# A gather, scan and log loop: the running maximum on VectorE alone, and the ring in three blocks of 18 columns

## The chip, the cores and the metric

One Trainium2 chip, one core. The metric is the device time of one execution in microseconds (us), lower is better; of the kernel before three runs are known. The engines in the profile are PE (TensorE), DVE (VectorE), ACT (ScalarE), POOL (GpSimd) and SP (SyncE), which here only issues DMAs.

## The reference, cut to what matters

```python
def _sage_conv(x, src, dst, Wl, bl, Wr):
    agg = jax.ops.segment_max(x[src], dst, num_segments=x.shape[0])
    agg = jnp.where(jnp.isfinite(agg), agg, 0.0)
    return agg @ Wl + bl + x @ Wr

h = jnp.maximum(_layernorm(x, axis=-1), 0.0)           # 6250 nodes x 128
h = leaky_relu(_sage_conv(h, src, dst, Wl1, bl1, Wr1))  # 128 -> 256
h = leaky_relu(_sage_conv(h, src, dst, Wl2, bl2, Wr2))  # 256 -> 256
h = leaky_relu(_sage_conv(h, src, dst, Wl3, bl3, Wr3))  # 256 -> 128
return x + h                                            # 200,000 edges, sorted by dst
```

Three layers of a graph network. In each, every node takes the maximum, feature by feature, over the rows of its incoming edges' source nodes; two matrix products follow. All is float32.

## The kernel before, in words

The 200,000 edges are laid out as 128 partitions x 1563 columns: each partition holds a run of consecutive edges. For each column one **gather** on POOL (line 309, an indirect DMA) fetches 128 source rows into a column of `ring` in SBUF. The ring has 54 columns in nine blocks of six; 29 steps go through the 1563 columns, the last with 51. In the first layer a row has 128 floats, in the other two 256.

VectorE then makes a running maximum along the columns (line 547, one SCALAR_TENSOR_TENSOR per column): new = max(old + restart, gathered), where `restart` is 0 inside a node's run of edges and a very large negative number at its first edge. Each column needs the one ahead of it. In this kernel the running maximum lives in three PSUM banks (`scan_ps`, which the profile names mm_ps, carry_ps and back_ps); ScalarE copies it back over the gathered column, two columns at a time (`lift`, line 832). SP writes each finished block to HBM, into `running_max_log` (line 923). ScalarE also copies the next step's source indices of a block into `index_stage` (line 843), from which the gathers read them.

Who waits for whom: a gather into a block waits until that block's indices are staged (line 303) and its former content is logged (line 305); the scan waits until the block has landed (line 540), for a free PSUM bank (line 545) and for the column ahead (line 546); the log waits for the lift (line 922). These counts grow through the loop, so most waits compare against a register.

In the first layer VectorE also builds 0/1 matrices for each block (`make_hot`, lines 526 and 530) that TensorE sums into a histogram of the nodes' degrees. TensorE and ScalarE meanwhile work out x @ Wr (`own_turn`, `own_project`, `keep_turned`, `keep_own`), two tiles of 128 nodes a step, spread over the blocks.

At the end of a layer POOL waits for all logs (line 323), repairs one row per partition where a node's run crosses partitions (`patch`, lines 325 and 330), and gathers each node's last running maximum from the log (line 340, 50 gathers), behind which the products and the activation of that layer run. The next layer's gathers begin when its table is stored.

Of the kernel before, what the change touches and what calls it, by code (L numbers as in the profile page):

```python
# [5 lines left out]
ALU = mybir.AluOpType  # L6
# [7 lines left out]
P = 128  # L14
LANE_BITS = 7
BLOCKS = 9
BLOCK_COLS = 6
# [3 lines left out]
BANKS = 3  # L21
STEP_PAIRS = RING_COLS // 2
BLOCK_PAIRS = BLOCK_COLS // 2
PRIMED = BANKS
# [9 lines left out]
def gnn_program(nc, x, src, dst, weights, out):  # L34
# [14 lines left out]
    SCANS = COLS + 1  # L49
    LAST_PAIRS = -(-LAST // 2)  # L50
    LIFTS = (STEPS - 1) * STEP_PAIRS + LAST_PAIRS
    STAGED = STEPS * BLOCKS
    assert STEP_PAIRS % BANKS == 0 and BLOCK_COLS % 2 == 0
    assert TILES % 2 == 0 and PAIRS % STORES == 0 and TILES < LAST
# [7 lines left out]

    def pairs_before(b, last):

        return min(b * BLOCK_PAIRS, LAST_PAIRS) if last else b * BLOCK_PAIRS

# [8 lines left out]
    with ExitStack() as ctx:  # L75
# [22 lines left out]
        src_t = sb("src_t", [P, STEPS * RING_COLS], I32)  # L98
        dst_t = sb("dst_t", [P, COLS], I32)
        restart = sb("restart", [P, COLS])  # L100
        dst_lane = sb("dst_lane", [P, COLS], BF16)
        dst_tile = sb("dst_tile", [P, COLS], BF16)
        index_stage = sb("index_stage", [P, BLOCKS, BLOCK_COLS], I32)
# [50 lines left out]
        scan_ps = [mm_ps[2], carry_ps, back_ps]  # L154
# [10 lines left out]
        index_staged, gathers_open = sem("index_staged"), sem("gathers_open")  # L165
        landed = [sem(f"landed{b}") for b in range(BLOCKS)]
        scan_done = sem("scan_done")
        logged = [sem(f"logged{b}") for b in range(BLOCKS)]
        lifted = sem("lifted")
        hot_ready, hot_used = sem("hot_ready"), [sem(f"hot_used{b}") for b in range(BLOCKS)]  # L170
# [57 lines left out]
        def _(pool):  # L228
# [62 lines left out]
            for l, (w, _n) in enumerate(shapes):  # L291
# [7 lines left out]
                def gather(i, first, last):  # L299
                    for b in used_blocks(last):  # L300


                        pool.wait_ge(index_staged, i * BLOCKS + (STAGED * l + b + 1))  # L303
# [3 lines left out]
                        for u in range(width(b, last)):  # L307
# [4 lines left out]
                                    ap=index_stage[:, b, u:u + 1].bitcast(U32), axis=0),  # L312
# [34 lines left out]
        def _(dve):  # L347
# [4 lines left out]
            if COLS < STEPS * RING_COLS:  # L352
                dve.memset(src_t[:, COLS:STEPS * RING_COLS], 0).then_inc(const_done, 1)
            else:
                dve.sem_inc(const_done, 1)
# [117 lines left out]
            def stage_first_step():  # L473
                for b in range(BLOCKS):
                    dve.tensor_copy(index_stage[:, b, :], src_t[:, b * BLOCK_COLS:(b + 1) * BLOCK_COLS]
                                    ).then_inc(index_staged, 1)

            stage_first_step()


# [25 lines left out]
            dve.memset(restart[:, 0:1], LOWEST).then_inc(prep_done, 1)  # L506

# [6 lines left out]
            for l, (w, n) in enumerate(shapes):  # L514
                kc = w // P

                def slot(c):

                    return scan_ps[c // 2 % BANKS][:, c % 2 * w:(c % 2 + 1) * w]

                def make_hot(i, b, wd):

                    dve.wait_ge(hot_used[b], i + 1)
                    at = bass.ds(i * RING_COLS + b * BLOCK_COLS, wd)
                    cols_b = slice(b * BLOCK_COLS, b * BLOCK_COLS + wd)
                    dve.tensor_tensor(hot[:, cols_b, 0:P],  # L526
                                      lane_ps.unsqueeze(1).to_broadcast([P, wd, P]),
                                      dst_lane[:, at].unsqueeze(2).to_broadcast([P, wd, P]),
                                      ALU.is_equal).then_inc(hot_ready, 1)
                    dve.tensor_tensor(hot[:, cols_b, P:HOT],  # L530
                                      lane_ps[:, 0:TILES].unsqueeze(1).to_broadcast([P, wd, TILES]),
                                      dst_tile[:, at].unsqueeze(2).to_broadcast([P, wd, TILES]),
                                      ALU.is_equal).then_inc(hot_ready, 1)
# [444 lines left out]
```

## Time and profile before

| | us |
|---|---|
| median of 3 runs | 6192.65 (6191.48 to 6192.9) |
| the profiled execution, its own time | 6190.93 |
| its span in the trace | 6189.2 |
| POOL busy | 4594.0 (74%) |
| DVE busy | 2640.7 (43%) |
| ACT busy | 1486.1 (24%) |
| PE busy | 716.7 (12%) |

The page gives busy time by engine, the chain of work that ended last, and the costliest groups of instructions. A POOL engine that is busy for 74% may still have no time to spare: the stretches between its instructions have to be looked at to tell a wait from the cost of starting the next instruction. The span holds three layers of about 2050 us each.

### The profile page before, as it was taken

To read this page: it belongs to the slowest core of one execution; us is meant where nothing else is said; L and a number is where in the kernel's file an instruction comes from. 1 tells how busy PE (TensorE), PEld (TensorE's weight loads), DVE (VectorE), ACT (ScalarE), POOL (GpSimd) and SP (SyncE) were. 2 spreads that over 40 slices of the span, in tenths; PEclk is the share of its full clock that TensorE was granted. 3 is DMA by queue.
4 is the path that set the end of the run, shared out by engine and by line. 5 is a ranking of instruction groups with operands and counts; after the bars stand their busy time and mean duration, and the time that the engine had idled before them with its cause. 6 is when DMAs were issued, how large, how long until landed. Compare 5 with 4: busy or idle time off the path is not lost.

```text
span 6189.2 us, 43265 instructions
## 1 busy us (share of the span) xinstructions
PE 716.7 (12%) x3385; PEld 434.1 (7%) x3385; DVE 2640.7 (43%) x5728; ACT 1486.1 (24%) x3620; POOL 4594.0 (74%) x4852
## 2 busy tenths in 40 slices
PE   1111111111100311111101110040000000000003
PEld 0000000000000200000000000030000000000002
DVE  5444444444444534333333433353333333334335
ACT  2111111111111322222222222222222222222222
POOL 5777777777776677777777777767777777777776
PEclk9999999999999655555555555575555555555556
DMA  4333333333333566666666666666666666666665
GB/s 133 108 105 108 108 105 108 106 107 108 104 106 101 161 216 212 214 214 212 216 211 214 212 214 211 209 192 212 214 213 213 215 211 215 212 214 214 209 211 164
DMA packets 377887, 1087.36 MB, mean 176 GB/s; under 512 B 94086, under 2 KB 146699, under 8 KB 377851
## 3 DMA queue, kind: packets, MB, share of 16 engines
q0 software_dynamic: 206720, 529.51, 31.9%
q1 hardware_dynamic: 147914, 537.81, 21.8%
q10 hardware_dynamic: 23216, 19.67, 1.3%
q14 instruction: 29, 0.23, 0.0%
q8 instruction: 8, 0.13, 0.0%
HBM read 554.47 MB, written 532.15 MB: 176 GB/s over the span
## 4 chain that ended last, share of the span: by engine, by line
POOL 72%; issue 24%; POOLq 1%; DMA 1%; DVE 1%; ACT 0%; PE 0%; SPq 0%; ACTq 0%; DVEq 0%
POOL ring L309 70%; POOL ring L340 2%; POOLq L306 1%; POOLq L303 0%; DVE agg L618 0%; ACT mm_ps L887 0%; DVE z_sum L625 0%; DMA ring<-features,index_stage 0%; DMA running_max_log<-ring 0%; DMA ring<-running_max_log,end_row 0%; DMA ring<-x 0%; PE mm_ps L774 0%; POOLq L317 0%; DVE stats L375 0%; DMA running_max_log<-patch,patch_row 0%
## 5 line engine op out<-in xcount | busy, mean ns | idle before, releaser
L309 POOL DMA_INDIRECT ring<-features,index_stage x4689 | 4445.4, 948 | 1493.4 <-issue 1456.7
L547 DVE SCALAR_TENSOR_TENSOR mm_ps<-back_ps,restart,ring 128x256 f32<-128x256 f32 (+1 forms) x783 | 351.0, 448 | 2899.6 <-DMA ring<-features,index_stage 2899.6
L832 ACT ACTIVATE ring<-back_ps 128x512 f32<-128x512 f32 (+1 forms) x780 | 410.4, 526 | 3598.9 <-DVE mm_ps L547 3598.9
L695 PE MATMUL mm_ps<-wr,h_turned 128*128 128x256 f32 (+1 forms) x500 | 224.9, 595 | 3012.0 <-ACT h_turned L851 3012.0
L832 ACT ACTIVATE ring<-carry_ps 128x512 f32<-128x512 f32 (+2 forms) x783 | 411.5, 526 | 508.1 <-DVE back_ps L547 508.1
L832 ACT ACTIVATE ring<-mm_ps 128x512 f32<-128x512 f32 (+1 forms) x783 | 412.0, 526 | 412.6 <-DVE carry_ps L547 412.6
L547 DVE SCALAR_TENSOR_TENSOR carry_ps<-mm_ps,restart,ring 128x256 f32<-128x256 f32 (+1 forms) x783 | 350.9, 448 | 113.6 <-DVE mm_ps L547 13.3
L547 DVE SCALAR_TENSOR_TENSOR back_ps<-carry_ps,restart,ring 128x256 f32<-128x256 f32 (+1 forms) x780 | 349.6, 448 | 111.9 <-DVE carry_ps L547 6.8
L547 DVE SCALAR_TENSOR_TENSOR mm_ps<-mm_ps,restart,ring 128x256 f32<-128x256 f32 (+1 forms) x783 | 351.0, 448 | 107.9 <-DVE mm_ps L547 6.7
L547 DVE SCALAR_TENSOR_TENSOR back_ps<-back_ps,restart,ring 128x256 f32<-128x256 f32 (+1 forms) x780 | 349.6, 448 | 110.5 <-DVE back_ps L547 6.9
L547 DVE SCALAR_TENSOR_TENSOR carry_ps<-carry_ps,restart,ring 128x256 f32<-128x256 f32 (+1 forms) x780 | 349.6, 448 | 107.4
L695 PEld LDWEIGHTS mm_ps<-wr,h_turned 128*128 128x128 f32 x500 | 131.0, 322 | 3061.1 <-ACT h_turned L851 3052.1
L711 PE MATMUL turn_ps<-ring 128*128 128x50 bf16 x1563 | 112.6, 219 | 1714.4 <-DVE ring L530 1714.4
L526 DVE TENSOR_TENSOR ring<-turn_ps,dst_lane 128x768 bf16<-128x768 f32 (+1 forms) x261 | 247.2, 947 | 7.0 <-issue 7.0
L711 PEld LDWEIGHTS turn_ps<-ring 128*128 128x128 bf16 x1563 | 77.4, 117 | 1786.8 <-DVE ring L530 1786.8
L340 POOL DMA_INDIRECT ring<-running_max_log,end_row x150 | 142.2, 948 | 56.4 <-issue 56.4
L697 PE MATMUL mm_ps<-b,ones 1*128 1x256 f32 (+1 forms) x300 | 161.3, 639 | 0.0
L843 ACT ACTIVATE index_stage<-src_t 128x6 int32 (+1 forms) x756 | 150.5, 199 | 0.0
L530 DVE TENSOR_TENSOR ring<-turn_ps,dst_tile 128x300 bf16<-128x300 f32 (+1 forms) x261 | 119.9, 459 | 0.0
L774 PE MATMUL mm_ps<-wl,agg 128*128 128x256 f32 (+1 forms) x500 | 115.4, 375 | 4.7 <-DVE agg L618 1.8
L687 PE MATMUL turn_ps<-ident,h_in 128*128 128x128 f32 x250 | 91.5, 449 | 30.4 <-DMA h_in<-features 30.4
L774 PEld LDWEIGHTS mm_ps<-wl,agg 128*128 128x128 f32 x500 | 86.9, 212 | 19.0 <-DVE agg L618 11.8
(98 smaller groups left out, 670.5 us busy)
## 6 DMA issues: line engine op xcount, KB each, us to landing
running_max_log<-ring SPq DMA_DIRECT2D x520, 768.0 KB, 3.9
running_max_log<-ring SPq DMA_DIRECT2D x262, 384.0 KB, 2.4
ring<-features,index_stage POOLq DMA_INDIRECT x4689
features<-h_out SPq DMA_DIRECT2D x50, 256.0 KB, 2.5
h_in<-features ACTq DMA_DIRECT2D x100, 128.0 KB, 2.7
ring<-x SPq DMA_DIRECT2D x5, 640.0 KB, 8.0
features<-ring SPq DMA_DIRECT2D x5, 640.0 KB, 4.0
h_in<-features ACTq DMA_DIRECT2D x50, 64.0 KB, 1.9
```

The costliest lines, as they stand in the source:

```text
L309: pool.indirect_dma_start(ring[:, c * w:(c + 1) * w], None, tables[l], bass.IndirectOffsetOnAxis(ap=index_stage[:, b, u:u + 1].bitcast(U32 ...
L340: pool.indirect_dma_start(ring[:, t * w:(t + 1) * w], None, logs[w], bass.IndirectOffsetOnAxis(ap=end_row[:, t:t + 1].bitcast(U32), axis=0 ...
L526: dve.tensor_tensor(hot[:, cols_b, 0:P], lane_ps.unsqueeze(1).to_broadcast([P, wd, P]), dst_lane[:, at].unsqueeze(2).to_broadcast([P, wd, P]),
L530: dve.tensor_tensor(hot[:, cols_b, P:HOT], lane_ps[:, 0:TILES].unsqueeze(1).to_broadcast([P, wd, TILES]), dst_tile[:, at].unsqueeze(2).to_ ...
L547: dve.scalar_tensor_tensor(out=slot(c), in0=slot(c - 1 if c else RING_COLS - 1), scalar=restart[:, bass.ds(i * RING_COLS + c, 1)], in1=rin ...
L687: turn = pe.transpose(turn_ps[0][:, c * P:(c + 1) * P], h_in[p][:, c * P:(c + 1) * P], ident[:, :])
L695: pe.matmul(mm_ps[p][:, 0:n], h_turned[p][:, c, :], wr_sb[l][:, c, :], start=(c == 0), stop=False)
L697: pe.matmul(mm_ps[p][:, 0:n], ones[0:1, :], b_sb[l][:, :], start=False, stop=True).then_inc(own_mm, 1)
L711: mm = pe.matmul(hist_ps[:, 0:TILES], hot[:, c, 0:P], hot[:, c, P:HOT], start=False, stop=False, skip_group_check=True)
L774: mm = pe.matmul(mm_ps[b][:, t * n:(t + 1) * n], agg[b][:, t * w + c * P:t * w + (c + 1) * P], wl_sb[l][:, c, :], start=(c == 0), stop=(c ...
L832: nc.scalar.activation(ring[:, c * w:(c + wd) * w], scan_ps[j % BANKS][:, 0:wd * w], ACT.Copy).then_inc(lifted, 1)
L843: nc.scalar.activation(index_stage[:, b, :], src_t[:, bass.ds(i * RING_COLS + (RING_COLS + b * BLOCK_COLS), BLOCK_COLS)], ACT.Copy).then_i ...
```

## The change

ScalarE drops out of the loop. VectorE's scan now reads the column ahead and the gathered column in the ring and writes the result over the gathered column, in place; the PSUM banks, the lift and ScalarE's staging go. The ring's 54 columns are three blocks of 18. VectorE itself stages the next step's indices of a block, together with that block's `restart` numbers (`stage_block`, one copy of 2 x 18 numbers), right behind the first column of the block that follows; that copy also tells SP that the block is scanned and may be logged, and POOL that its indices are there. One count of scanned columns is set back by 54 at the start of each step, so that the waits between columns are against constants. The 0/1 matrices of the first layer are made for all 54 columns at once, and x @ Wr is no longer interleaved.

```diff
-BLOCKS = 9
-BLOCK_COLS = 6
+BLOCKS = 3
+BLOCK_COLS = 18
...
-                        pool.wait_ge(index_staged, i * BLOCKS + (STAGED * l + b + 1))
+                        pool.wait_ge(block_scanned, i * BLOCKS + (SIGNED * l + b + 1))
...
                 def slot(c):
-                    return scan_ps[c // 2 % BANKS][:, c % 2 * w:(c % 2 + 1) * w]
+                    return ring[:, c * w:(c + 1) * w]
...
+                def stage_block(i, b, ahead):
+                    dve.tensor_copy(stage[:, b, :, :],
+                                    edges[:, :, bass.ds((i + ahead) * RING_COLS + b * BLOCK_COLS, BLOCK_COLS)]
+                                    ).then_inc(block_scanned, 1)
+
                 def scan_step(i, last):
-                    for b in used_blocks(last):
-                        if l == 0:
-                            make_hot(i, b, width(b, last))
+                    dve.wait_ge(column_scanned, RING_COLS)
+                    dve.sem_inc(column_scanned, -RING_COLS)
+                    if l == 0:
+                        make_hot(i, LAST if last else RING_COLS)
+                    for b in range(BLOCKS):
                         dve.wait_ge(landed[b], i * (DMA * BLOCK_COLS) + (LANDED[b] * l + DMA * width(b, last)))
                         for u in range(width(b, last)):
                             c = b * BLOCK_COLS + u
-                            if c % 2 == 0:
-                                dve.wait_ge(lifted, i * STEP_PAIRS + (LIFTS * l + c // 2 + 1))
-                            dve.wait_ge(scan_done, i * RING_COLS + (SCANS * l + c + 1))
+                            if c:
+                                dve.wait_ge(column_scanned, c)
                             dve.scalar_tensor_tensor(
                                 out=slot(c), in0=slot(c - 1 if c else RING_COLS - 1),
-                                scalar=restart[:, bass.ds(i * RING_COLS + c, 1)],
-                                in1=ring[:, c * w:(c + 1) * w], op0=ALU.add, op1=ALU.max).then_inc(scan_done, 1)
+                                scalar=restart_now[:, b, u:u + 1],
+                                in1=slot(c), op0=ALU.add, op1=ALU.max).then_inc(column_scanned, 1)
+                            if u == 0:
+                                dve.wait_ge(column_scanned, c + 1)
+                                if b == 0:
+                                    stage_block(i, BLOCKS - 1, 0)
+                                elif last:
+                                    stage_block(0, b - 1, 0)
+                                else:
+                                    stage_block(i, b - 1, 1)
+                    if last:
+                        dve.wait_ge(column_scanned, LAST)
+                        dve.sem_inc(column_scanned, -LAST)
+                        dve.sem_inc(block_scanned, 1)
...
-                def lift(i, b, last):
-                    for j in range(pairs_before(b, last), pairs_before(b + 1, last)):
...
-                def lift_step(i, last, own_tiles, more):
...
+                def keep_pair(j, more):
+                    for p in range(2):
+                        keep_turned(j, p, more)
+                        keep_own(j, p)
...
-                        sp.wait_ge(lifted, i * STEP_PAIRS + (LIFTS * l + PRIMED + pairs_before(b + 1, last)))
+                        sp.wait_ge(block_scanned, i * BLOCKS + (SIGNED * l + BLOCKS + b + 1))
                         sp.dma_start(log_block(l, i, b, columns), ring[:, c * w:(c + columns) * w]
```

VectorE's instructions in the loop of the second layer, kernel before, the first three columns of a block (ISA and REGISTER_ALU rows are waits and the arithmetic for them; 128x256 is one column):

```order
L547 ISA [waits scan_done]
L547 SCALAR_TENSOR_TENSOR mm_ps<-back_ps,restart,ring 128x256
L546 REGISTER_ALU
L547 ISA [waits scan_done]
L547 SCALAR_TENSOR_TENSOR mm_ps<-mm_ps,restart,ring 128x256
L545 REGISTER_ALU
L546 REGISTER_ALU [waits lifted]
L547 ISA [waits scan_done]
L547 SCALAR_TENSOR_TENSOR carry_ps<-mm_ps,restart,ring 128x256
```

The same place now, the first two of a step's three blocks:

```order
L540 SCALAR_TENSOR_TENSOR ring<-ring,stage 128x256 [waits landed0]
L525 ISA [waits column_scanned]
L525 COPY stage<-edges 128x36
L540 SCALAR_TENSOR_TENSOR ring<-ring,stage 128x256 [waits column_scanned] x17
L540 SCALAR_TENSOR_TENSOR ring<-ring,stage 128x256 [waits column_scanned,landed1]
L525 ISA [waits column_scanned]
L525 COPY stage<-edges 128x36
L540 SCALAR_TENSOR_TENSOR ring<-ring,stage 128x256 [waits column_scanned] x17
```

Both inputs of the instruction are now in the ring, where one was in PSUM; the waits stand inside the instruction; the copy that releases the block before comes behind the first column of each block.

SP at the end of the second layer, kernel before (1536 numbers are a block of six columns, 768 the last three columns):

```order
L923 DMA running_max_log<-ring 128x1536 [waits lifted] x8
L923 DMA running_max_log<-ring 128x768 [waits lifted]
```

The same place now (4608 are 18 columns, 3840 the last 15):

```order
L887 DMA running_max_log<-ring 128x4608 [waits block_scanned] x2
L887 DMA running_max_log<-ring 128x3840 [waits block_scanned]
```

What is scanned and logged behind a layer's last gather grows from three columns to fifteen.

## Rows read from the trace of the kernel before

**Rows 1.** The page's head and busy times; the chain that ended last, shares by line.

```profile
span 6189.2 us, 43265 instructions
...
PE 716.7 (12%) x3385; PEld 434.1 (7%) x3385; DVE 2640.7 (43%) x5728; ACT 1486.1 (24%) x3620; POOL 4594.0 (74%) x4852
...
by line: POOL ring L309 70.4%; issue 24.4%; POOL ring L340 1.5%; POOLq L306 0.5%; POOLq L303 0.3%; DVE agg L618 0.3%; ACT mm_ps L887 0.3%; DVE z_sum L625 0.3%; DMA ring<-features,index_stage 0.2%; DMA running_max_log<-ring 0.2%; DMA ring<-r
```

**Rows 2.** The costliest groups of the page: busy, mean ns of one, idle before and its releaser.

```profile
L309 POOL DMA_INDIRECT ring<-features,index_stage x4689 | 4445.4, 948 | 1493.4 <-issue 1456.7
...
L526 DVE TENSOR_TENSOR ring<-turn_ps,dst_lane 128x768 bf16<-128x768 f32 (+1 forms) x261 | 247.2, 947 | 7.0 <-issue 7.0
...
L530 DVE TENSOR_TENSOR ring<-turn_ps,dst_tile 128x300 bf16<-128x300 f32 (+1 forms) x261 | 119.9, 459 | 0.0
```

**Rows 3.** POOL's timeline, 3000 to 3080 us: start, duration, instruction, idle before it.

```profile
2999.70 0.95 POOL L309 DMA_INDIRECT ring<-features,index_stage  x1 [0.30 <-issue]
...
3004.71 0.95 POOL L309 DMA_INDIRECT ring<-features,index_stage  x1 [0.30 <-issue]
...
3079.91 0.95 POOL L309 DMA_INDIRECT ring<-features,index_stage  x1 [0.30 <-issue]
```

**Rows 4.** The timeline of POOL and DVE at the start of the gathers, same columns.

```profile
37.37 0.97 DVE L487 TENSOR_SCALAR restart<-dst_t 128x1563 int32<-128x1563 int32 x1
37.79 1.68 POOL L309 DMA_INDIRECT ring<-features,index_stage  x1 [36.41 <-DMA features<-ring]
38.38 0.98 DVE L490 CAST dst_tile<-restart 128x1563 bf16<-128x1563 int32 x1
...
39.45 1.03 DVE L493 TENSOR_SCALAR restart<-dst_t,cols 128x1563 f32<-128x1563 int32 x1
39.78 1.53 POOL L309 DMA_INDIRECT ring<-features,index_stage  x1 [0.30 <-issue]
...
40.59 1.78 DVE L496 TENSOR_REDUCE cols<-restart 128x1 f32<-128x1563 f32 x1
41.61 0.95 POOL L309 DMA_INDIRECT ring<-features,index_stage  x1 [0.30 <-issue]
...
42.60 1.78 DVE L501 TENSOR_TENSOR restart<-dst_t 128x1562 f32<-128x1562 int32 x1
42.86 2.71 POOL L309 DMA_INDIRECT ring<-features,index_stage  x1 [0.31 <-issue]
...
44.48 0.97 DVE L505 TENSOR_SCALAR restart<-restart 128x1562 f32<-128x1562 f32 x1
```

**Rows 5.** DVE's groups by shape: busy, mean ns of one, idle before.

```profile
L547 DVE SCALAR_TENSOR_TENSOR carry_ps<-mm_ps,restart,ring 128x256 f32<-128x256 f32 x522 | 257.4, 493 | 79.0 <-DVE mm_ps L547 13.3
...
L547 DVE SCALAR_TENSOR_TENSOR carry_ps<-mm_ps,restart,ring 128x128 f32<-128x128 f32 x261 | 93.6, 359 | 34.6
...
L597 DVE TENSOR_TENSOR incoming<-carry_scan,join_row 128x127 f32<-128x127 f32 x5 | 1.2, 278 | 0.0
```

**Rows 6.** The chain at the three layers' ends: start, us, what; in order of time.

```profile
1994.30 3.01 DMA ring<-features,index_stage
1999.16 2.73 DMA running_max_log<-ring
...
4043.61 4.19 DMA ring<-features,index_stage
4050.37 2.80 DMA running_max_log<-ring
...
6097.39 4.29 DMA ring<-features,index_stage
6104.25 2.81 DMA running_max_log<-ring
```

**Rows 7.** DMA queues: packets, MB, share of 16 engines' span.

```profile
q0 software_dynamic: 206720, 529.51, 31.9%
q1 hardware_dynamic: 147914, 537.81, 21.8%
```

More of the change, by code:

```diff
@@ L48, in gnn_program @@
     LOG_ROWS = P * COLS + 1
[L49 to L54, printed above, removed]
+    SIGNED = STEPS * BLOCKS + 1
+    assert TILES % 2 == 0 and PAIRS % STORES == 0 and (BLOCKS - 1) * BLOCK_COLS < LAST
     def width(b, last):
@@ L164, in gnn_program @@
         join_diag, join_spread = sem("join_diag"), sem("join_spread")
-        index_staged, gathers_open = sem("index_staged"), sem("gathers_open")
+        gathers_open = sem("gathers_open")
         landed = [sem(f"landed{b}") for b in range(BLOCKS)]
-        scan_done = sem("scan_done")
+        column_scanned = sem("column_scanned")
+        block_scanned, restart_staged = sem("block_scanned"), sem("restart_staged")
         logged = [sem(f"logged{b}") for b in range(BLOCKS)]
-        lifted = sem("lifted")
-        hot_ready, hot_used = sem("hot_ready"), [sem(f"hot_used{b}") for b in range(BLOCKS)]
+        hot_ready, hot_used = sem("hot_ready"), sem("hot_used")
         count_ready, count_spread, ends_step = sem("count_ready"), sem("count_spread"), sem("ends_step")
@@ L352, in _ @@
             if COLS < STEPS * RING_COLS:
[L353 removed]
+                dve.memset(edges[:, :, COLS:STEPS * RING_COLS], 0).then_inc(const_done, 1)
             else:
@@ L471, in _ @@
                 dve.wait_ge(sort_done, 6 * DMA)
[L473 to L478, printed above, removed]
+            dve.tensor_copy(stage[:, 0:BLOCKS - 1, 0, :],
+                            src_t[:, 0:(BLOCKS - 1) * BLOCK_COLS].rearrange("p (b u) -> p b u", u=BLOCK_COLS)
+                            ).then_inc(block_scanned, BLOCKS - 1)
             dve.tensor_scalar(restart[:, :].bitcast(I32), dst_t[:, :], P - 1, None,
@@ L668, in _ @@
         def _(pe):
-            for b in range(BLOCKS):
-                pe.sem_inc(hot_used[b], 1)
+            pe.sem_inc(hot_used, 1)
             pe.wait_ge(order_checked, 3)
@@ L704, in own_pair, with histogram @@
                         own_project(j, p)
-                def histogram(i, b, last):
-                    pe.wait_ge(hot_ready, i * (2 * BLOCKS) + 2 * (b + 1))
-                    for u in range(width(b, last)):
-                        c = b * BLOCK_COLS + u
+                def histogram(i, columns):
+                    pe.wait_ge(hot_ready, i * 2 + 2)
+                    for c in range(columns):
                         mm = pe.matmul(hist_ps[:, 0:TILES], hot[:, c, 0:P], hot[:, c, P:HOT],
                                        start=False, stop=False, skip_group_check=True)
-                    mm.then_inc(hot_used[b], 1)
+                    mm.then_inc(hot_used, 1)
                 if l == 0:
@@ L741, in _ @@
                         own_pair(i)
-                pe.wait_ge(lifted, LIFTS * (l + 1) + PRIMED)
+                pe.wait_ge(block_scanned, SIGNED * (l + 1) + BLOCKS - 1)
                 for c in range(kc):
@@ L861, in keep_own @@
                                          ACT.Copy).then_inc(own_done, 1)
[L863 to L870 removed]
+                def keep_pair(j, more):
+                    for p in range(2):
+                        keep_turned(j, p, more)
+                        keep_own(j, p)
                 load(0, 0)
                 load(1, 1)
[L874 to L880 removed]
+                with act.Fori(0, PAIRS - 1) as j:
+                    keep_pair(j, True)
+                keep_pair(PAIRS - 1, False)
                 for q in range(PAIRS):
```

90 lines of the change are left out of this document (26 added, 64 removed).

## The prediction

> **What bounds the kernel now.** I read the page's busy times first, then the chain that ended last, then POOL's timeline. POOL is busy for only 74% of the span [rows 1], which looks like slack; the chain says otherwise: 70.4% of it are the gathers of line 309 and 24.4% "issue", time in which nothing was waited for [rows 1]. The group of line 309 agrees: 4689 gathers of 948 ns, and of the 1493.4 us idle ahead of them 1456.7 are "issue" [rows 2]. In the timeline each gather takes 0.95 us and the next starts 0.30 us later; 64 of them lie between the starts at 2999.70 and 3079.91, so 80.21/64 = 1.253 us each [rows 3]. 4689 x 1.253 = 5875 of the 6189.2 us. VectorE, ScalarE and the logs only keep up. So the whole loop of VectorE may become twice as fast and give nothing; the questions are whether the change alters 1.253, makes POOL wait, or lengthens the layers' ends.
>
> **What the change removes.** ScalarE's lifts and staging go, and on VectorE the waits ahead of a column (79.0/522 = 0.15 us [rows 5]). Neither is on POOL's chain: worth 0. Nine block starts a step become three; the gap before a gather is 0.30 us whether it follows in its block or not (all 64 of that stretch, ten blocks' worth, stand alike [rows 3]): worth 0, with a doubt that is priced below as rival F.
>
> **What it adds on POOL's clock.** The scan before read one input from PSUM and one from SBUF, and gathers beside it take 0.95 us [rows 3]. Now both inputs are in SBUF. The trace shows such an instruction beside gathers just once, in the preparation [rows 4]. The gather at 42.86 starts inside L501, which reads two SBUF inputs from 42.60 to 44.38, and takes 2.71 us. L505, a one-input instruction from SBUF to SBUF that starts at 44.48, cannot be the cause alone: undisturbed, the gather would have ended at 43.81, ahead of it. The neighbours tell at which points a gather is held. The one at 39.78 starts inside L493 (until 40.48) and ends at 41.31, 0.83 later, so it was held 0.95 - 0.83 = 0.12 us behind its start. The one at 37.79 starts inside L487 (until 38.34), lies under L490 (38.38 to 39.36) and ends at 39.47, 0.11 behind it: it got past its first point in the 0.04 us between the two and was held once more near its end. The gather at 41.61, beside the reduction L496, takes 0.95. VectorE itself is not held: L487 and L490 keep their 1.01 us step. I take it that an instruction with two SBUF inputs holds the early point until it ends, that 0.04 us between two instructions let one gather by, and (from L501 nothing can be read on it) that it does not hold the late point.
>
> Duration of a column: L501 with 1562 numbers takes 1.78 us [rows 4] and L597, also two SBUF inputs, with 127 takes 0.278 [rows 5]: 1.046 ns per number, so 0.413 us for 256 and 0.279 for 128 (with PSUM they were 0.493 and 0.359 [rows 5]). With 0.04 between (L487's end to L490's start) a column comes every 0.453 us, and 0.319 in the first layer.
>
> Second and third layer: a block's 18 columns take 8.15 us. A gather that begins in it meets a busy VectorE with 0.413/0.453 and then waits 0.206 on average: 0.188 us. 8.15/(1.253 + 0.188) = 5.7 gathers, 1.07 us a block; 3 blocks x 29 steps x 2 layers = 174 blocks: 186 us. First layer: 0.279/0.319 x 0.140 = 0.122; 18 x 0.319 = 5.74 us hold 4.2 gathers, 0.51 us, 87 blocks: 44. Together 230. But a gather that was let go at the end of one instruction comes to its next early point 1.253 us later, and three columns are 1.359, so from the second on each waits only 0.106; in the first layer four columns are 1.276, 0.023. Then a block costs 0.188 + 4.7 x 0.106 = 0.69 and 0.122 + 3.2 x 0.023 = 0.20: 120 + 17 = 137 us. The lock depends on hundredths of the column time, so I take the middle of 137 and 230, **185 us**, and keep 0 and the two-hold case (rival C) as ends. Below 0 nothing speaks: beside an idle and beside a busy VectorE of before a gather takes 0.95.
>
> **The layers' ends.** Behind the last gather of the second layer, landing takes 4.19 us from its start (3.2 from its end), three columns are scanned and lifted, and the log of 384 KB takes 2.80, until 4053.17: 9.56 us from 4043.61; in the third 9.67, in the first 7.59 [rows 6]. Now 15 columns follow the landing, behind the first of them the copy that releases block 1, which waits for that column and holds the other 14 up: 15 x 0.453 + about 0.2 = 7.0. The log queue moved 537.81 MB while taking 21.8% of 16 engines' span [rows 7]: 398 GB/s at full use. So 384 KB are 1.0 of the 2.80 us and 1.8 are fixed; 15 columns of 128 KB take 1.8 + 4.9. Sum 4.2 + 7.0 + 6.7 = 17.9 (the block ahead of it, 18 columns logged from one column behind the landing, ends at 4.2 + 0.7 + 1.8 + 5.9 = 12.6 and leaves the queue free for the last one's data only then: 17.5, the same). That is +8.3 in each of two layers. First layer: 3.0 + 5.0 + 1.8 + 2.5 = 12.3, +4.7. **+21 us.**
>
> **What I cost at nothing.** Reuse of the ring: block 0 is released one column behind block 1's landing and needed again 18 gathers behind block 1's last, 22.6 us. Of that go 3.2 landing, 0.7 column and copy, 1.8 + 11.9 for 18 columns if the log gets only half of the 398 GB/s (the gathers' queue takes 31.9% on average [rows 7]): 17.6, 5 us to spare. Queued behind a late log would be SP's next log and POOL's next block. The 0/1 matrices at once: 9 x (0.95 + 0.46) = 12.7 us [rows 2] behind block 2's scan of 5.7, and block 0 lands 22.6 us after block 2: 18.4, 4 to spare. x @ Wr without interleaving runs at a layer's start, under some 1900 us of gathers; uncovered it could cost up to PE's whole 716.7 us [rows 1]. The 261 copies (3 a step) of about 0.2 us meet one early point in six: 261 x 0.16 x 0.1 = 4 us, left out.
>
> **Sum.** 6190.9 (the profiled execution's own time, 1.7 us below the median of the runs shown) + 185 + 21 = **6397 us**.
>
> **Rivals.** B, gathers are not held by two-input instructions: only the ends change, 6212. For it: L501 is a single case with L505 right behind. The Trainium skill, "SBUF — State Buffer", section "Who interferes with whom", tells of a probe in which tensor_tensor did not stall a GpSimd DMA, because writing descriptors needs the shared pair's write side and tensor_tensor takes only its read side; by that alone the sum would be B's, but the same section has two SBUF inputs contend with an instruction that reads SBUF, which a gather with indices in SBUF does, and L501's row sides with that. C, the late point is held too: 0.71 us from early to late point round up to two columns (0.906), 0.54 on to the next also: 1.81 us a gather, 4.5 gathers and 2.5 us a block, 435, and 1.24 x 87 = 108 in the first layer: 6755. G, the gather in its turn holds VectorE: columns pass only between gathers, each pair 0.949 + 0.413 = 1.362 us, 18 columns outlast a block's 18 gathers, so every step takes 54 x 1.362 = 73.5, 5.9 more, x 58 = 342; in the first layer 0.279 fits into the gap of 0.30: 6554. Against it L487 and L490 with their even step. The same section's rule that whoever issues first keeps the pair for its whole instruction gives this G; the even step disagrees. D, the 0.04 us are too short and a gather waits for the whole block: about 7.5 x 174 + 5.1 x 87 = 1750, near 7960; the gather at 37.79 speaks against. E, the log holds the ring: from 18.7 us of log on; at 100 GB/s (23.6 + 1.8) 6.7 us a block x 174, 7380. F, the other side: POOL's waits at block starts are on its path after all. The chain gives L306 0.5% and L303 0.3% [rows 1], 50 us; two thirds go, 33, and if gathers are not held, the end is 6191 + 21 - 33 = 6179, not slower. It decides if a block's first gather starts later than 0.30 us behind the last, which the rows don't show.
>
> **How the numbers follow.** Forecast 0.60, B 0.13, C 0.09, G 0.06, D 0.03, E 0.03, F 0.06. 0.2% (12 us, about what a measurement can tell from no change) lies at 6180 and 6205. Faster: two thirds of F, 0.04. Same: the rest of F and the part of B whose ends cost under 12 us, 0.06. Slower 0.90. The forecast's own range is 6310 to 6480. For 8 in 10 I take 6205 to 6600: left out are F, C, D and E, 0.21.
>
> **What would show it.** Mean of line 309: 0.95 us outside scans, above 1.05 beside them, in whole numbers of columns between starts; columns of 0.41 and 0.28 us, 0.45 and 0.32 apart. B shows all gathers at 0.95, C ends on column ends, G columns that start at gather ends, E POOL idle on the log. 18 us from the last gather to the patch's gather. The forecast is wrong if POOL keeps 1.253 us throughout, or if its gaps grow instead of its gathers.

## The result

The changed kernel takes 6294.88 us (median of 8 runs, 6293.99 to 6297.23) against 6191.53 for the kernel before on the same chip: 1.0168 times as long, 95% interval 1.0156 to 1.0179, 103 us slower. The forecast was slower by 206, at 6397; the measured time lies inside the range of 6205 to 6600 and below the forecast's own range of 6310 to 6480. The changed kernel's span is 6294.0 us, 104.8 longer than before.

The page of the changed kernel, its head, its busy times and the two groups of the loop (busy, mean ns of one, idle before and its releaser):

```profile
span 6294.0 us, 22442 instructions
...
PE 677.1 (11%) x3385; PEld 424.9 (7%) x3385; DVE 2611.0 (41%) x5518; ACT 209.4 (3%) x500; POOL 4684.2 (74%) x4852
...
L299 POOL DMA_INDIRECT ring<-features,stage x4689 | 4535.7, 967 | 1493.4 <-issue 1454.8
L540 DVE SCALAR_TENSOR_TENSOR ring<-ring,stage 128x256 f32<-128x256 f32 (+1 forms) x4689 | 2075.8, 443 | 3543.3 <-DMA ring<-features,stage 3394.5
```

Against [rows 1, 2]: the idle ahead of the gathers is the same to the tenth, 1493.4 us; the gathers themselves took 90.3 us more, 4535.7 for 4445.4. ScalarE fell from 1486.1 to 209.4 us without any effect on the time, and VectorE hardly got cheaper, 2611.0 for 2640.7.

POOL's groups at the layers' ends in the kernel before, the last gathers and the patch's:

```profile
L340 POOL DMA_INDIRECT ring<-running_max_log,end_row x150 | 142.2, 948 | 56.4 <-issue 56.4
...
L325 POOL DMA_INDIRECT patch<-running_max_log,patch_row x3 | 2.8, 947 | 26.6 <-DMA running_max_log<-ring 26.6
```

The same two groups of POOL in the changed kernel:

```profile
L330 POOL DMA_INDIRECT ring<-running_max_log,end_row x150 | 142.1, 948 | 51.5 <-issue 44.8 <-DMA running_max_log<-patch,patch_row 6.7
...
L315 POOL DMA_INDIRECT patch<-running_max_log,patch_row x3 | 2.8, 944 | 45.5 <-DMA running_max_log<-ring 45.5
```

The wait ahead of the patch's gather (L325, now L315) grew from 26.6 to 45.5 us in three layers, 18.9; the idle ahead of the 150 last gathers (L340, now L330) shrank from 56.4 to 51.5. So 90.3 + 18.9 - 4.9 = 104.3 of the 104.8 us are found.

One stretch of POOL and VectorE in the second layer, changed kernel (start, duration, instruction):

```profile
3000.42 0.48 DVE L540 SCALAR_TENSOR_TENSOR ring<-ring,stage 128x256 f32<-128x256 f32 x1 [13.41 <-DMA ring<-features,stage]
...
3001.15 8.87 DVE L540 SCALAR_TENSOR_TENSOR ring<-ring,stage 128x256 f32<-128x256 f32 x17
3001.39 1.06 POOL L299 DMA_INDIRECT ring<-features,stage  x1 [0.30 <-issue]
...
3002.75 0.94 POOL L299 DMA_INDIRECT ring<-features,stage  x1 [0.30 <-issue]
3004.00 1.06 POOL L299 DMA_INDIRECT ring<-features,stage  x1 [0.30 <-issue]
3005.37 0.95 POOL L299 DMA_INDIRECT ring<-features,stage  x1 [0.30 <-issue]
3006.63 1.07 POOL L299 DMA_INDIRECT ring<-features,stage  x1 [0.30 <-issue]
3008.00 0.95 POOL L299 DMA_INDIRECT ring<-features,stage  x1 [0.30 <-issue]
3009.26 1.06 POOL L299 DMA_INDIRECT ring<-features,stage  x1 [0.30 <-issue]
3010.62 0.95 POOL L299 DMA_INDIRECT ring<-features,stage  x1 [0.30 <-issue]
```

Beside the scan every second gather takes 1.06 us, and once VectorE is through all take 0.95, as in [rows 3]. The 17 columns take 8.87 us, one every 0.524. From one long gather to the next it is 2.61 to 2.63 us: five columns.

### Where in a column a gather is held

For every gather that starts while columns run I took from the trace's records how far behind the start of the latest column it starts, and how long it lasts ("held" below means longer than 0.96 us). Columns of 256 numbers (second and third layer) and of 128 (first layer), changed kernel:

```
start behind column's start   gathers  mean us   ends behind column's start
256 numbers: 0.04 to 0.06        514    0.948     0.996
             0.18 to 0.20          9    1.111     1.300
             0.22 to 0.26        580    1.066     1.306
             0.28 to 0.30         26    1.012     1.300
             0.32 to 0.34          3    0.978     1.301
             0.40 to 0.42          2    0.947     1.349
128 numbers: 0.00 to 0.02         58    0.946     0.960
             0.10 to 0.12         83    1.062     1.171
             0.18 to 0.20          8    0.984     1.170
             0.22 to 0.24         18    0.946     1.180
             0.30 to 0.32        131    0.946     1.259
```

A gather that starts early in a column is not held. One that starts between 0.095 and 0.357 us behind the start of a 256-number column always ends 1.30 behind it, so it was let go as if it had started at 0.357; later ones are free again. With 128 numbers the held part is 0.097 to 0.223. It is 0.26 and 0.13 us long, about 1 ns per number, while the instructions last 0.488 and 0.352.

Where this held part lies in the instruction shows at its end: with both widths a held gather ends 0.82 us behind the end of its column (1.30 - 0.485 and 1.170 - 0.352 with the columns' usual lengths). The gather at 39.78 ended 0.82 us behind the end of L493 too (0.83 from the rounded rows [rows 4]), which fits one point of the gather, some 0.13 us behind its start (the prediction read 0.12 there). Taken at that point the hold lasts until the instruction ends, as forecast; what does not hold is the first 0.22 us of a column, 0.095 + 0.13, and the gathers that come to the point in that time go by.

From the held part follows the rhythm (theory S). A gather let go at 0.357 meets the next column's count 1.2515 us later; 0.357 + 1.252 - 2 x 0.524 = 0.561 is 0.037 into the third column, free; one more gather on it stands at 0.24, held for 0.11. So two gathers per five columns, one of them long. Followed by such a rule gather for gather, with a scan that starts 0.25 to 0.40 us behind a gather's start, the changed kernel would lose 41 us in each of the last two layers and 10 in the first, 92; measured are 90.3. This rule was made from this trace; the experiments test it on others.

### The profile page after: what moved, and what is told of

The parts are those of the page before. It is cut to its first block and busy times, and to the rows that moved or that the text cites. A ratio compares the mean times of both kernels' runs of the same rounds, so it can differ in the third digit from the quotient of the medians.

```text
span 6294.0 us, 22442 instructions
## 1 busy us (share of the span) xinstructions
PE 677.1 (11%) x3385; PEld 424.9 (7%) x3385; DVE 2611.0 (41%) x5518; ACT 209.4 (3%) x500; POOL 4684.2 (74%) x4852
## 5 line engine op out<-in xcount | busy, mean ns | idle before, releaser
L299 POOL DMA_INDIRECT ring<-features,stage x4689 | 4535.7, 967 | 1493.4 <-issue 1454.8
L540 DVE SCALAR_TENSOR_TENSOR ring<-ring,stage 128x256 f32<-128x256 f32 (+1 forms) x4689 | 2075.8, 443 | 3543.3 <-DMA ring<-features,stage 3394.5
L514 DVE TENSOR_TENSOR ring<-turn_ps,dst_lane 128x6912 bf16<-128x6912 f32 (+1 forms) x29 | 213.0, 7344 | 9.6 <-DVEq L531 9.6
L849 ACT ACTIVATE agg<-zeros 128x512 f32<-128x512 f32 x75 | 47.4, 631 | 4058.0 <-PE mm_ps L769 4058.0
L330 POOL DMA_INDIRECT ring<-running_max_log,end_row x150 | 142.1, 948 | 51.5 <-issue 44.8
L823 ACT ACTIVATE h_turned<-turn_ps 128x256 f32<-128x256 f32 (+1 forms) x150 | 52.2, 348 | 1581.9 <-PE turn_ps L689 1576.0
L518 DVE TENSOR_TENSOR ring<-turn_ps,dst_tile 128x2700 bf16<-128x2700 f32 (+1 forms) x29 | 85.7, 2954 | 0.0
L699 PEld LDWEIGHTS mm_ps<-b,ones 1*128 1x128 f32 x300 | 71.7, 294 | 73.0 <-issue 73.0
L525 DVE COPY stage<-edges 128x36 int32 (+1 forms) x261 | 60.5, 232 | 37.8 <-DVE ring L540 17.2
L832 ACT ACTIVATE own<-mm_ps 128x256 f32 (+2 forms) x150 | 52.3, 349 | 391.8 <-PE mm_ps L699 391.8
L757 PE MATMUL turn_ps<-ident,ring 128*128 128x128 f32 x250 | 56.2, 316 | 77.5 <-DMA ring<-running_max_log,end_row 76.6
```

Of the source, the lines that this page charges most:

```text
L299: pool.indirect_dma_start(ring[:, c * w:(c + 1) * w], None, tables[l], bass.IndirectOffsetOnAxis(ap=stage[:, b, 0, u:u + 1].bitcast(U32), ...
L330: pool.indirect_dma_start(ring[:, t * w:(t + 1) * w], None, logs[w], bass.IndirectOffsetOnAxis(ap=end_row[:, t:t + 1].bitcast(U32), axis=0 ...
L514: dve.tensor_tensor(hot[:, 0:columns, 0:P], lane_ps.unsqueeze(1).to_broadcast([P, columns, P]), dst_lane[:, at].unsqueeze(2).to_broadcast( ...
L518: dve.tensor_tensor(hot[:, 0:columns, P:HOT], lane_ps[:, 0:TILES].unsqueeze(1).to_broadcast([P, columns, TILES]), dst_tile[:, at].unsqueez ...
L525: dve.tensor_copy(stage[:, b, :, :], edges[:, :, bass.ds((i + ahead) * RING_COLS + b * BLOCK_COLS, BLOCK_COLS)]).then_inc(block_scanned, 1)
L540: dve.scalar_tensor_tensor(out=slot(c), in0=slot(c - 1 if c else RING_COLS - 1), scalar=restart_now[:, b, u:u + 1], in1=slot(c), op0=ALU.a ...
```

## The experiments

They ran on two other chips, on which the kernel before takes 6176.6 to 6180.5 us; each is compared with the runs of before beside it. A gather that is not held lasts 0.945 to 0.946 us there (0.948 on the first chip), 4433 to 4436 us for all 4689 [the rows of the first and of the eighth experiment], and the longer gathers of a run are its L299 sum less that.

### The changed kernel again

> The changed kernel unchanged, as the reference for its neighbours on this chip. Every theory: about 1.017 times the kernel before, gathers with a mean of 0.967 us.

Measured: 6282.44 us against 6176.59, 1.0171 (1.0154 to 1.0188); the gathers' mean is 0.965. The loss is the same on another chip.

### One: the first input from PSUM

```diff
-out=slot(c), in0=slot(c - 1 if c else RING_COLS - 1),
+out=slot(c), in0=mm_ps[2][:, 0:w],
...
-dve.memset(slot(RING_COLS - 1), 0.0).then_inc(column_scanned, RING_COLS)
+dve.memset(mm_ps[2][:, 0:w], 0.0).then_inc(column_scanned, RING_COLS)
```

> The scan's first input is read from a PSUM tile instead of the column ahead in the ring; the running maximum is so left out, all else of the changed kernel stays. Theory S (an instruction with two SBUF inputs holds a gather while its numbers stream, about 1.05 ns each): gathers back to 0.948 us everywhere, the 90 us of longer gathers go, about 6204 us. Rival Q (the gathers are longer because 2304 KB logs crowd the DMA queues, or because of the ring of three blocks): gathers stay at a mean of 0.967 us, about 6295 us.

Measured: 6193.82 us against 6180.45, 1.0021 (1.0012 to 1.0031). POOL's group of the gathers in this kernel:

```profile
L299 POOL DMA_INDIRECT ring<-features,stage x4689 | 4436.0, 946 | 1492.4 <-issue 1449.9 <-DMA features<-ring 36.4 <-DMA running_max_log<-ring 6.1
```

The columns of 256 numbers, from VectorE's groups by shape of the same kernel:

```profile
L540 DVE SCALAR_TENSOR_TENSOR ring<-mm_ps,stage,ring 128x256 f32<-128x256 f32 x3126 | 1510.4, 483 | 2382.0 <-DMA ring<-features,stage 2282.7
```

No gather is held any more, at the same ring, the same blocks and the same logs. Q falls: the 90 us come with the second SBUF input. What is left, 13.4 us, are the layers' ends (18.9 - 4.9 = 14.0 above). And the instruction is not shorter with SBUF than with PSUM: 0.483 us here against 0.488. The Trainium skill, "SBUF — State Buffer", section "Who interferes with whom", has a VectorE instruction with at most one SBUF input, outside the two-port modes, not contend with GpSimd, and one with two contend with a GpSimd instruction that reads SBUF; both agree with these two kernels, 4436.0 and 4535.7 us.

### Two: nine blocks of six

```diff
-BLOCKS = 3
-BLOCK_COLS = 18
+BLOCKS = 9
+BLOCK_COLS = 6
```

> The changed kernel with nine blocks of six columns again; the scan stays in SBUF. Theory S: the same number of columns is scanned beside gathers, so gathers stay long (about 85 to 90 us in all); the wait ahead of the patch gather falls from 45.5 us in three layers back to about 27, 19 us less: about 6276 us. Rival Q: the gathers become short again with the small logs and the whole loss goes: about 6190 us.

Measured: 6236.41 us against 6180.45, 1.0092 (1.0075 to 1.0108). POOL's groups of the loop's gathers and of the patch's, kernel with nine blocks:

```profile
L299 POOL DMA_INDIRECT ring<-features,stage x4689 | 4492.3, 958 | 1491.9 <-issue 1453.7 <-DMA features<-ring 36.7 <-DVE stage L525 0.9
...
L315 POOL DMA_INDIRECT patch<-running_max_log,patch_row x3 | 2.8, 943 | 24.5 <-DMA running_max_log<-ring 24.5
```

The ends are as foreseen, 24.5 us ahead of the patch's gather. The longer gathers are 4492.3 - 4436 = 56, not 85 to 90: S had the right sign of what stays, Q (all goes) is wrong, and the size was missed by 30. With only six columns a scan ends before the second long gather of the rhythm: 501 gathers of the last two layers are held, about one for each of 522 blocks, against 677 in 174 blocks of 18. My rule gave 40 us a layer here and 25 were measured; where in its rhythm a scan starts matters more with short blocks, and I had taken the start from the blocks of 18. With the starts that this trace shows, the same rule gives 26 us a layer.

### Three: each column twice

```diff
+times = 2 if l else 1
...
+for k in range(times):
+    if c or k:
+        dve.wait_ge(column_scanned, times * c + k)
     dve.scalar_tensor_tensor(
...
```

> In the second and third layer each column's scan instruction is issued twice in a row (the second gives the same maximum again). Theory S, with held windows of 0.268 us every 0.522 us over 36 instead of 18 instructions a block: 69 instead of 41 us a layer of longer gathers, plus 15 more instructions behind the landing in each of two layers' ends, 16 us: about 6366 us. Rival P (only the start of a block's scan costs something, once a block): only the ends, about 6311 us.

Measured: 6357.36 us in one run, against 6180.45; the forecast less the 11 us by which this chip is faster is 6355. The same two groups of POOL, kernel with each column twice:

```profile
L299 POOL DMA_INDIRECT ring<-features,stage x4689 | 4583.8, 978 | 1490.9 <-issue 1440.5 <-DMA features<-ring 36.3 <-DMA running_max_log<-ring 14.0
...
L315 POOL DMA_INDIRECT patch<-running_max_log,patch_row x3 | 2.8, 943 | 61.4 <-DMA running_max_log<-ring 61.4
```

4583.8 - 4436 = 148 us of longer gathers (2 x 69 + 10 = 148 were expected), and 61.4 ahead of the patch, 15.9 more than in the changed kernel (16 expected). P is wrong: the cost goes on for as long as VectorE scans.

### Four: a constant in place of the restart operand

```diff
-scalar=restart_now[:, b, u:u + 1],
+scalar=0.0,
```

> The scan's per-partition restart operand is replaced by the constant 0.0, so the restarts at node borders are left out. Theory S with the operand as the cause of the missing 0.07 us: columns last about 0.42 us and come every 0.453; held windows stay 0.268 us long but come oftener, 50 to 60 us a layer instead of 41, the first layer about 10 as now: 20 to 40 us slower than the changed kernel, less 3 us at the ends, 6310 to 6330 us. Rival: the operand costs nothing and the 0.488 us come from reading both inputs in SBUF: no change, 6295 us.

Measured: 6311.14 us in one run, 131 above before, where the changed kernel was 106 above it on the other of the two chips: 25 slower, as theory S had it. POOL's gathers with the constant:

```profile
L299 POOL DMA_INDIRECT ring<-features,stage x4689 | 4556.2, 972 | 1492.0 <-issue 1451.9 <-DMA features<-ring 36.7 <-DMA running_max_log<-ring 3.3
```

VectorE's columns by shape in the same kernel:

```profile
L540 DVE SCALAR_TENSOR_TENSOR ring<-ring 128x256 f32<-128x256 f32 x3126 | 1328.8, 425 | 2671.7 <-DMA ring<-features,stage 2576.2
L540 DVE SCALAR_TENSOR_TENSOR ring<-ring 128x128 f32<-128x128 f32 x1563 | 460.1, 294 | 1174.8 <-DMA ring<-features,stage 1127.0
```

The operand costs 0.063 and 0.058 us a column: 0.425 and 0.294 without it, near the 0.413 and 0.279 that I had worked out from instructions without such an operand. A faster column makes the kernel slower: columns now come every 0.46 us, three are 1.38, and of the 1026 gathers that start beside a scan in the last two layers 916 are held; with the first layer it is 120 us in all. A held gather ends 1.244 us behind its column's start, 0.06 earlier than with the operand, and again 0.82 behind its end: the operand's time stands ahead of the held part.

### Five: the restart operand at a register's address

```diff
-scalar=restart_now[:, b, u:u + 1],
+scalar=restart[:, bass.ds(i * RING_COLS + c, 1)],
```

> One part of the change undone: the restart operand is read from the full table at an address in a register, so that a wait and address arithmetic stand ahead of every column again; ring, blocks and the two SBUF inputs stay. Columns should come every 0.63 to 0.65 us instead of 0.522 (0.50 instead of 0.385 in the first layer). Theory S (a gather is held only if it starts 0.085 to 0.353 us behind a column's start, then until 0.353): two columns are then nearly one gather's 1.253 us, so a gather let go once stays in the free part: 18 to 33 us a layer of longer gathers instead of 41, and about 3 instead of 10 in the first; the ends cost 15 x 0.115 x 3 = 5 us more: 15 to 45 us FASTER than the changed kernel although VectorE is slower. Rival L (what counts is how long VectorE scans, 11.5 instead of 9.4 us a block): holds grow by a fifth, 18 us, and the ends 5: some 20 us slower than the changed kernel.

Measured: 6216.49 us against 6176.59, 1.0066 (1.0049 to 1.0083): 66 us faster than the changed kernel beside it, with a slower VectorE. POOL's gathers with the register's address:

```profile
L299 POOL DMA_INDIRECT ring<-features,stage x4689 | 4455.1, 950 | 1491.2 <-issue 1451.2 <-DMA features<-ring 36.4 <-DMA running_max_log<-ring 3.7
```

A scan in the second layer from the timeline of the same kernel:

```profile
3015.32 10.55 DVE L540 SCALAR_TENSOR_TENSOR ring<-ring,edges 128x256 f32<-128x256 f32 x17
3015.44 1.19 POOL L299 DMA_INDIRECT ring<-features,stage  x1 [0.30 <-issue]
...
3016.93 0.95 POOL L299 DMA_INDIRECT ring<-features,stage  x1 [0.30 <-issue]
3018.19 0.95 POOL L299 DMA_INDIRECT ring<-features,stage  x1 [0.30 <-issue]
3019.45 0.95 POOL L299 DMA_INDIRECT ring<-features,stage  x1 [0.30 <-issue]
3020.70 0.96 POOL L299 DMA_INDIRECT ring<-features,stage  x1 [0.31 <-issue]
```

17 columns in 10.55 us, one every 0.629, two 1.258: just above a gather's own 1.2515. The first gather is held, 1.19 us; from then on each one starts where the hold ends and waits 0.01. L falls. S had the sign, and a size of 15 to 45 that was too small: 22 us of longer gathers are left of 90, as two columns came nearer to one gather than I had assumed.

### Six: half the width

```diff
-return ring[:, c * w:(c + 1) * w]
+return ring[:, c * w:c * w + P]
```

> In the second and third layer the scan works on the first 128 of a column's 256 numbers only; the other half of the running maximum is left out, all else stays. Theory S: windows shrink to 0.134 us every 0.385, as in the first layer: 10 to 24 us a layer of longer gathers instead of 41, and 15 x 0.137 us less at each of two ends, 4 us: 40 to 65 us faster than the changed kernel. Rival F (an instruction costs a gather the same whatever its width): 41 a layer stay, only the 4 us of the ends go.

Measured: 6224.05 us in one run, 58 below the changed kernel beside it. POOL's gathers with half the width:

```profile
L299 POOL DMA_INDIRECT ring<-features,stage x4689 | 4469.5, 953 | 1491.7 <-issue 1453.3 <-DMA features<-ring 36.6 <-DMA running_max_log<-ring 1.8
```

4469.5 - 4433 = 37 us of longer gathers. Held gathers of all three layers now end 1.170 us behind their column's start, as they did in the first layer alone. F falls: the width sets the length of the hold.

### Seven: one SBUF input

```diff
-dve.scalar_tensor_tensor(
-    out=slot(c), in0=slot(c - 1 if c else RING_COLS - 1),
-    scalar=restart_now[:, b, u:u + 1],
-    in1=slot(c), op0=ALU.add, op1=ALU.max)
+dve.tensor_scalar(slot(c), slot(c), restart_now[:, b, u:u + 1], None, ALU.add)
```

> The scan instruction is replaced by a tensor_scalar in place, which adds the restart operand to the gathered column: one SBUF input, SBUF output; the maximum and the dependence on the column ahead are left out, the waits stay. If only a second SBUF input holds a gather: mean back to 0.946 us, 6176 plus 14 at the ends, about 6190 us on this chip. If a one-input instruction from SBUF to SBUF holds too, as L493, L490 and L505 did at the start of the trace of before, and at both points of a gather: columns of about 0.35 us every 0.385, windows of about 0.13 us met twice a gather, 20 to 80 us of longer gathers, 6210 to 6270 us.

Measured: 6247.9 us in one run, against 6179.95. POOL's gathers with one input:

```profile
L299 POOL DMA_INDIRECT ring<-features,stage x4689 | 4495.4, 959 | 1491.6 <-issue 1454.0 <-DMA features<-ring 36.7 <-DMA running_max_log<-ring 0.9
```

Its columns of 256 numbers, from VectorE's groups by shape:

```profile
L540 DVE TENSOR_SCALAR ring<-ring,stage 128x256 f32<-128x256 f32 x3126 | 1205.1, 386 | 2742.9 <-DMA ring<-features,stage 2644.1
```

One input from SBUF to SBUF holds a gather as well, 4495.4 - 4433 = 62 us. Held gathers end 1.171 us behind the start of a column of 256 numbers, where two inputs let them go at 1.30, and 0.82 behind its end as before: the held part is half as long, 0.13 us of a column's usual 0.353. A gather is not held a second time. It is VectorE that waits there: by the trace's records all 636 columns of 256 numbers that start 0.46 to 0.69 us behind a gather's start last 0.51 us instead of 0.353 and end 0.11 us behind that gather's end (the mean of 386 ns mixes both). The Trainium skill, "SBUF — State Buffer", section "Who interferes with whom", lists tensor_scalar among the operations that can take the pair of ports which VectorE shares with GpSimd, and "VectorE: DVE Perf Modes", section "Mode 2×_2P — use both read ports for one tensor", has it take two numbers at a time; the hold of half the length agrees with both. The first of these sections also says that in such a mode whoever issues first keeps the pair for the whole instruction and the other fully blocks; the trace agrees in that each side here waits for the other's end, but not for the whole instruction: the first 0.2 of a column's 0.353 us hold no gather, and a column that starts in a gather's first 0.4 us is not held.

### Eight: the kernel before with three blocks

```diff
-BLOCKS = 9
-BLOCK_COLS = 6
+BLOCKS = 3
+BLOCK_COLS = 18
...
-                            if b in (0, 4):
-                                own_turn(i, b // 4)
-                            elif b in (2, 6):
-                                own_project(i, b // 4)
+                            if b < 2:
+                                own_turn(i, b)
+                                own_project(i, b)
...
```

> The kernel before with the ring in three blocks of 18 columns, and x @ Wr interleaved behind two of them; the scan stays in PSUM with ScalarE's lift. Theory S: gathers stay at 0.948 us, only the layers' ends grow, 15 columns at 0.53 to 0.59 us and a larger log: the wait ahead of the patch gather from 27 to about 50 us in three layers, 20 to 25 us slower than the kernel before. Rival Q' (a ring of three blocks costs the gathers something by itself, as logs and landings crowd): gathers above 0.95 us, 50 us slower or more.

Measured: 6193.71 us against 6176.59, 1.0028 (1.0017 to 1.0038), 17 us slower. POOL's groups of the loop's gathers and of the patch's in this kernel (its lines are those of before):

```profile
L309 POOL DMA_INDIRECT ring<-features,index_stage x4689 | 4432.6, 945 | 1491.3 <-issue 1454.5 <-DMA features<-ring 36.5 <-DMA running_max_log<-ring 0.3
...
L325 POOL DMA_INDIRECT patch<-running_max_log,patch_row x3 | 2.8, 942 | 49.1 <-DMA running_max_log<-ring 49.1
```

No gather is longer; the ends alone cost 49.1 - 26.6 = 22.5 us and give 5.0 back at the last gathers. The two parts of the change are thus told apart: the ring of 18 costs 13 to 17 us at the ends, the scan in SBUF the rest.

### Nine: nine blocks and registers together

Both diffs of the second and the fifth experiment.

> The changed kernel with two parts undone together: nine blocks of six, and the restart operand at a register's address (columns every 0.63 us). Theory S with its lock: from the second gather on a block costs next to nothing, but the first gather that starts in a block's scan meets a window at any place; nine such first gathers a step instead of three. So 30 to 90 us of longer gathers against 20 with three blocks; the ends are those of the kernel before: 6205 to 6265 us, no better than three blocks with registers (6216). Rival A (the two gains measured apart, 46 us by nine blocks and 66 us by registers, add up): about 6170 us, below the kernel before.

Measured: 6256.59 us against 6179.95, 1.0125 (1.0109 to 1.0142). POOL's gathers with both:

```profile
L299 POOL DMA_INDIRECT ring<-features,stage x4689 | 4514.2, 963 | 1491.5 <-issue 1454.2 <-DMA features<-ring 36.4 <-DVE stage L525 0.6
```

4514.2 - 4433 = 81 us of longer gathers: worse than either part alone (56 and 22), inside the 30 to 90 of theory S. A falls. The reading that theory S gives, not tried by itself: each block begins with a first gather at any place of the rhythm, and the lock has only five columns to pay off. No kernel of this study beats the one before, and nothing points to one: as long as a scan beside the gathers reads both inputs from SBUF, some gathers are held.

## Why the prediction was right or wrong

**The bound** was right: the loop runs at POOL's pace, and 1277 us less of ScalarE work gave nothing. Idle ahead of the gathers is 1493.4 us before and after.

**The two SBUF inputs** as the cause, read from one gather beside L501 [rows 4], were right, and the first experiment shows it: rival B (no hold) is wrong. Its other reading, that VectorE is not held, holds too for this instruction: columns keep 0.524 us from one to the next beside gathers, so rival G is wrong. (With one input it was not so: the seventh experiment's columns wait for gathers.) Rival C (the late point) and rival D (a whole block's wait) are wrong as well: held gathers end at one fixed distance from a column's start, so nothing holds them a second time, and half of the gathers beside a scan are not held at all.

**The step that failed** is which gathers a column holds: I took every gather that begins while VectorE is busy, so the whole 0.413 us of a column, with a mean wait of half of it. The end was right, held gathers end 0.82 us behind their column's end; but a column's first 0.22 us hold none, and 0.26 of 0.488 us are left (0.13 of 0.352 in the first layer). L501 could not tell it: the gather beside it starts 0.26 us behind its start, inside the held part. The term of 185 us measured 90.3.

**The column's duration** failed beside it: 0.413 us were forecast, with 0.453 from one to the next; measured are 0.488 and 0.524. I had put the scan's extra time of before down to PSUM; it is the per-partition operand (the fourth experiment: 0.425 without it; the first: 0.483 with one input in PSUM). With the true columns and holds over the whole column the way of the prediction would give three columns, 1.57 us, per gather, 0.32 more each: (0.22 + 5 x 0.32) x 174 in the last two layers alone are 317 us, an estimate. With nearly the forecast's columns and the true holds the fourth experiment measured 120. So it is the shorter hold that brought the result below the forecast. The longer column took some 30 more off beside the true hold, where it would have added much beside the assumed one. That the time lies inside the range speaks for the cause, not for these two sizes.

**The lock** onto whole numbers of columns, taken half into account as "the middle", sets the size along with the hold's length: with the same two inputs the gathers cost 90, 120 or 22 us more as columns come every 0.524, 0.46 or 0.629 us. The 185 that the middle gave lies above all three.

**The layers' ends** were forecast at +21; the wait ahead of the patch grew by 18.9. The second layer's end, changed kernel:

```profile
4098.15 0.94 POOL L299 DMA_INDIRECT ring<-features,stage  x1 [0.30 <-issue]
4100.86 0.48 DVE L540 SCALAR_TENSOR_TENSOR ring<-ring,stage 128x256 f32<-128x256 f32 x1 [9.58 <-DMA ring<-features,stage]
4101.38 0.18 DVE L525 COPY stage<-edges 128x36 int32<-128x36 int32 x1
4101.48 7.25 DVE L540 SCALAR_TENSOR_TENSOR ring<-ring,stage 128x256 f32<-128x256 f32 x14
...
4115.75 0.94 POOL L315 DMA_INDIRECT patch<-running_max_log,patch_row  x1 [16.65 <-DMA running_max_log<-ring]
```

The patch's gather in the same layer's timeline of the kernel before:

```profile
4054.04 0.95 POOL L325 DMA_INDIRECT patch<-running_max_log,patch_row  x1 [9.49 <-DMA running_max_log<-ring]
```

From the last gather's start to the patch's it is 17.6 us, before 10.4 (4043.61 [rows 6] to 4054.04): +7.2 where +8.3 was forecast (to the log's landing, one step ahead). Landing took 2.7 instead of 4.2 us, the columns 0.52 instead of 0.45 each. Unforeseen were the 4.9 us that came back behind it.

**The terms at nothing** were nothing: of the idle ahead of the gathers 1.8 us are put down to the log (0.3 before), so rival E did not come, and the logs of 2304 KB land in 8.4 us where 13.7 were allowed for. Rival F did not come either: the gaps are the same with three blocks and with nine.

## What to carry to other kernels

Where one engine's pace sets the time, look in the trace not for who is busy but for what can lengthen that engine's own instruction, and search the whole trace, the preparation too, for the one place where the new operand combination already stands beside it. One such place shows that the instruction is lengthened, not by which part of the other. A periodic instruction beside a periodic one locks onto it: the loss follows from the ratio of the two periods, so a faster column can cost more and a slower one less, and a price worked out as a mean may be off by a factor of several.

## What the runs showed of the hardware that was not expected

- A VectorE instruction with two SBUF inputs holds an indirect gather of POOL only if the gather starts 0.095 to 0.357 us behind its start with 256 numbers (0.488 us long), 0.097 to 0.223 with 128 (0.352). In every kernel of this study a gather held by a column ends 0.81 to 0.82 us behind the column's end. One SBUF input and one from PSUM hold it not at all; one SBUF input alone, written back to SBUF, holds it half as long and is itself held.
- A per-partition operand costs a SCALAR_TENSOR_TENSOR 0.06 us (0.488 to 0.425, 0.352 to 0.294), and that time stands ahead of the held part.
- The first of the 50 last gathers of a layer starts 2.13 us (first layer) behind the patch's store in the changed kernel, 3.77 before; with three blocks the idle ahead of L330 is 51.5 us (51.4 to 51.5 in the experiments), with nine 56.4. What causes it was not tried.
- Rows 4 have the gather at 37.79 end 0.11 us behind L490, which I read as a second, late hold. All twelve traces of this case show it twice: the first gather, 1.13 to 1.68 us long, ends 0.12 us behind that cast's end, and the gather beside L501 ends 0.12 us behind the end of L505 (lines L475, L486 and L490 in the changed kernel). So instructions with one input and some 1560 numbers do hold a gather late as well. The seventh experiment's columns of 256 numbers do not, there the column waits; what decides which of the two waits stays open.
